# A four-layer model on one core: another order of TensorE's work in layer 3's attention

**Profile.** One profiled execution on the slowest core, in us unless ns is written; L12 is line 12 of the kernel. 1 busy time (PEld: TensorE's weight loads), 2 busy tenths in 40 slices (PEclk: granted clock), 3 DMA queues, 4 the chain that ended last, 5 costly groups with the idle time before them and its releaser, 6 DMA issues. The chain is left out here.

```text
span 2165.1 us, 30741 instructions
## 1 busy us (share of the span) xinstructions
PE 2027.3 (94%) x9509; PEld 1152.1 (53%) x9510; DVE 1189.9 (55%) x3849; ACT 712.0 (33%) x1202; POOL 417.6 (19%) x611
## 2 busy tenths in 40 slices
PE   7999999899979699999899899995999899999899
PEld 4444444455545366666544444443666577777644
DVE  1446365687747478888501355423333577777433
ACT  1111111254512146666600122110223355555510
POOL 1000001113325212222321122203443100000050
PEclk9999999999999779999999999997999699999999
DMA  7030110112127758888752355379544477777572
GB/s 298 0 121 0 59 47 13 59 69 81 59 90 184 171 91 137 135 130 136 178 217 97 117 156 168 118 252 270 155 143 144 80 131 130 132 137 132 150 274 92
DMA packets 144875, 278.94 MB, mean 129 GB/s; under 512 B 56973, under 2 KB 67350, under 8 KB 131895
## 3 DMA queue, kind: packets, MB, share of 16 engines
q1 hardware_dynamic: 129942, 233.36, 42.7%
q0 software_dynamic: 6560, 21.50, 3.7%
q10 hardware_dynamic: 8272, 22.88, 3.0%
HBM read 188.22 MB, written 85.26 MB: 126 GB/s over the span
## 5 line engine op out<-in xcount | busy, mean ns | idle before, releaser
L2067 DVE CUSTOM_DVE_ANT_0 g_MS<-g_pX,g_MASK 128x256 f32<-128x256 f32 (+3 forms) x512 | 231.1, 489 | 78.7 <-PE g_pX L2126 74.3
L2067 DVE CUSTOM_DVE_ANT_0 d_MS<-d_pX,d_MASK 128x256 f32<-128x256 f32 (+3 forms) x512 | 228.7, 489 | 52.7 <-PE d_pX L2126 45.1
L2015 ACT ACTIVATE g_PT<-g_pS 128x1024 f32<-128x1024 f32 (+1 forms) x192 | 166.0, 882 | 75.3 <-PE g_pS L2142 74.2
L1815 PE MATMUL f_pA<-f_W,f_XT 128*128 128x512 f32 x384 | 175.8, 600 | 5.9 <-PEq L44 5.9
L2015 ACT ACTIVATE d_PT<-d_pS 128x1024 f32<-128x1024 f32 (+1 forms) x192 | 162.2, 882 | 57.8 <-PE d_pS L2139 57.7
L2126 PE MATMUL d_pX<-d_KS,d_QS 96*128 96x256 f32 (+3 forms) x512 | 158.5, 384 | 16.0 <-DVEq L2059 13.5
L2126 PE MATMUL g_pX<-g_KS,g_QS 96*128 96x256 f32 (+3 forms) x512 | 156.2, 379 | 7.2 <-DVEq L2059 4.4
L2139 PE MATMUL g_pS<-g_QS,g_KS 104*128 104x256 f32 (+3 forms) x512 | 135.9, 345 | 0.5 <-ACT g_PT L2015 0.2
L2126 PEld LDWEIGHTS d_pX<-d_KS,d_QS 96*128 96x128 f32 x512 | 86.3, 199 | 84.0 <-issue 39.9
L2042 POOL TENSOR_SCALAR_AFFINE_SELECT d_PT<-d_PT 128x512 f32<-128x512 f32 x128 | 81.2, 636 | 257.3 <-ACT d_PT L2015 216.3
L2126 PEld LDWEIGHTS g_pX<-g_KS,g_QS 96*128 96x128 f32 x512 | 89.0, 200 | 71.2 <-issue 48.8
(11 more groups left out here) (381 smaller groups left out, 3377.0 us busy)
## 6 DMA issues: line engine op xcount, KB each, us to landing
d_QS<-c_q SPq DMA_DIRECT2D x64, 256.0 KB, 4.4
d_KS<-c_k SPq DMA_DIRECT2D x128, 128.0 KB, 5.7
g_QS<-f_q SPq DMA_DIRECT2D x64, 256.0 KB, 4.4
g_KS<-f_k SPq DMA_DIRECT2D x128, 128.0 KB, 5.6
m_W<-in_w SPq DMA_DIRECT2D x12, 1024.0 KB, 15.0
j_ys<-j_Y SPq DMA_DIRECT2D x48, 256.0 KB, 3.3
f_v<-f_V SPq DMA_DIRECT2D x4, 1088.0 KB, 4.6
g_V<-f_v SPq DMA_DIRECT2D x32, 136.0 KB, 2.3
```

The lines of the kernel that those rows point to most:

```text
L1815: ins = pe.matmul(pA[:, t % 2, m, 0:width], XT[b % 2][:, c, t * P:(t + 1) * P], W[:, c, at:at + width], start=(c == 0), stop=(c == KC - 1))
L2015: act.activation(PT[i % 2][:, heads[0]:heads[-1] + 1, OFF[j]:OFF[j] + N], scores_of(u), ACT.Exp, scale=SCALE).then_inc(exp_ready, 1)
L2067: ins = dve.tensor_tensor_reduce(MS[:, u % (2 * GH), e * N:(e + 1) * N], maxima_of(i * TOPS, u)[:, e], MASK[:, S - N:S], 1.0, -BIG, ALU.ad ...
```

**Old kernel.**

| what | before |
|---|---|
| device time, median of 3 (lowest to highest) | 2168.45 us (2163.29 to 2171.45) |
| the profiled execution's own time | 2166.75 us |
| its span in the profile | 2165.1 us |
| TensorE matmuls busy, of the span | 2027.3 us (94%) |
| VectorE busy | 1189.9 us (55%) |
| ScalarE busy | 712.0 us (33%) |
| layer 3's value products (1024 matmuls), first and last start | 1726.2 and 2047.3 us |

**Task.**

```python
def _L3_attn_ref(x, wq, wk, wv, wo):
    B, T, C = x.shape
    n_head = 32
    h = C // n_head
    ...
    q, k, v = (proj(wq), proj(wk), proj(wv))
    sin, cos = _rope_tables(T, h, x.dtype)
    q = _apply_rope(q, sin, cos)
    k = _apply_rope(k, sin, cos)
    scores = jnp.einsum('bnth,bnsh->bnts', q, k) * (1.0 / math.sqrt(h))
    causal = jnp.tril(jnp.ones((T, T), dtype=bool))
    scores = jnp.where(causal, scores, -jnp.inf)
    attn = jax.nn.softmax(scores, axis=-1)
    out = jnp.einsum('bnts,bnsh->bnth', attn, v)
    out = out.transpose(0, 2, 1, 3).reshape(B, T, C)
    return jnp.einsum('btc,dc->btd', out, wo)
```

**Modification.**

```diff
-                    if u == 2 and from_group(n, 1):
+                    if u == (2 if select else 4) and from_group(n, 1):
                         out_rows(n)
...
+                if select:
...
+                else:
+                    pe.wait_ge(m_loaded[i % 2], 16 * (2 * r + i // 2 + 1))
+                    score_unit(i, n, 0)
+                    score_unit(i, n, 1)
+                    if ahead:
+                        pe.wait_ge(loaded[i2], 16 * NL * (r + (i + 2) // NBUF + 1))
+                        if isinstance(n, int) and n < 2:
+                            pe.wait_ge(ones_set[i2], 2)
+                    beside((0, 1))
+                    score_unit(i, n, 2)
+                    beside((2,))
+                    if more(n, 1):
+                        turn_maxima(n + 1)
+                    beside((3,))
+                    score_unit(i, n, 3)
+                    beside((4, 5))
+                    if behind:
+                        values_of((0, 1, 2, 3))
+                    beside((6, 7))
+                    score_unit(i, n, 4)
+                    beside((8,))
+                    score_unit(i, n, 5)
+                    beside((9, 10))
+                    if behind:
+                        turn_out(n)
```

More of the change, by code:

```diff
@@ L2193, in beside @@
                         tops(i2, n + 2, units)
[L2195 to L2221, removed]
@@ L2222, in turn @@
-                beside((9,))
-                score_unit(i, n, 5)
-                beside((10,))
+                if select:
[5 more added lines that the diff above has]
+                            pe.wait_ge(ones_set[i2], 2)
+                    beside((0,))
+                    score_unit(i, n, 1)
+                    if behind:
+                        values_of((0,))
+                    beside((1,))
+                    score_unit(i, n, 2)
[5 more added lines that the diff above has]
+                    if behind:
+                        values_of((1,))
+                    beside((4, 5))
+                    if behind:
+                        values_of((2, 3))
+                    beside((6, 7))
+                    score_unit(i, n, 4)
+                    beside((8,))
+                    if behind:
+                        turn_out(n)
+                    beside((9,))
+                    score_unit(i, n, 5)
+                    beside((10,))
+                else:
+                    pe.wait_ge(m_loaded[i % 2], 16 * (2 * r + i // 2 + 1))
+                    score_unit(i, n, 0)
+                    score_unit(i, n, 1)
+                    if ahead:
+                        pe.wait_ge(loaded[i2], 16 * NL * (r + (i + 2) // NBUF + 1))
+                        if isinstance(n, int) and n < 2:
+                            pe.wait_ge(ones_set[i2], 2)
+                    beside((0, 1))
+                    score_unit(i, n, 2)
+                    beside((2,))
+                    if more(n, 1):
+                        turn_maxima(n + 1)
+                    beside((3,))
+                    score_unit(i, n, 3)
+                    beside((4, 5))
+                    if behind:
+                        values_of((0, 1, 2, 3))
+                    beside((6, 7))
+                    score_unit(i, n, 4)
+                    beside((8,))
+                    score_unit(i, n, 5)
+                    beside((9, 10))
+                    if behind:
+                        turn_out(n)
```

**After the run.** Change in run time: +0.41%.

The changed kernel takes 2179.76 us (median of 5, 2174.65 to 2181.33) against 2168.45 us (median of 5): ratio 1.0041, 95% interval 1.0024 to 1.0058. It is slower by 5 to 13 us.

What follows compares the result with a forecast made beforehand. The prediction took TensorE's order of work to bound the kernel, with VectorE not far behind. Saving -0.45 plus waits +0.6 gave +0.15 us a turn, over 31 turns about +4 us: 2172 us, range 2154 to 2188.

Steps and rivals of the forecast that it cites:

- TensorE's order of work bounds it, and no engine behind it is far off.: Layer 3's attention: TensorE busy in all 100.00 us of a sample, VectorE in 77.32; a turn lasts 10.49 us.
- Three blocks become one, TensorE saves 0.4 to 0.55 us a turn: Value products in column tiles: each block's entry and exit costs 0.2 to 0.3 us; merging saves 12 to 17 us over 31 turns.
- New waits of 0.5 to 0.7 us: Waits a turn at the sixth maxima unit, for VectorE, and the third score unit, for its exponential (0.1 to 0.2 us).
- Without a pause: VectorE, from the last two maxima units to the sixth unit's start: busy 5.6 to 5.8 us, TensorE wanting it after about 5.2.
- The later copy of the sums and the last transposes have slack.: Copy of the sums and output transposes, now later in the turn: claimed to have slack, with no term in the sum.
- The sum, +0.15 us a turn and +4 us in all.: Layer 3's turn: saving -0.45 plus new waits +0.6 us, over 31 turns; no difference, slightly on the slow side.
- the two named waits: In layer 3's turn: the sixth maxima unit's wait for VectorE and the third score unit's for its exponential, together 0.5 to 0.7 us.
- The way to the other side: VectorE keeps up, its waits hide behind weight loads, full saving stands: about 2154 us; faster by over 0.5% had chance 0.23.

**Why the prediction was right, and which of its terms were off.**

**The main cause.** The time got longer because the new order feeds VectorE unevenly, and TensorE then waits for VectorE: in a traced turn these waits come to 0.51 us, more than the 0.38 us that TensorE saves elsewhere; a wait for an exponential (0.10 us) and longer turns where the loop comes round (0.05 us on average) make up the rest of the 0.29 us. That VectorE's speed decides is shown by an experiment on both orders. When VectorE's reductions of layer 3 were cut to half of their columns, the changed order's disadvantage of 0.29 us a turn (10.78 against 10.48) became an advantage of 0.08 us (10.32 against 10.39), and the two kernels took 2158.22 and 2158.45 us.

How the order starves VectorE is read from the traces. TensorE runs the one value block in 2.28 us, but VectorE can be fed ahead of it with only two score-maxima units, as `pX` has two halves; it reduces them in about 1 us and idles 2.1 us. What it missed it must make up in the rest of the turn, where the maxima units now stand closer together. Two runs bear this out. All value products in one block, done alone in the kernel before, took a turn from 10.48 to 10.89 us and the kernel to 2184.01 us (ratio 1.0075, 1.0056 to 1.0094). And in the new order with three value blocks, moving one value tile from ahead of two maxima units to behind them took a turn from 11.08 to 10.78 us, with the same instructions on TensorE.

**The parts depend on each other.** Along one path they add up so: from the kernel before (10.48 us a turn) the value block alone gives +0.41 us (10.89). Two score units first, with the fourth maxima unit ahead of the fourth score unit and the transposes of the maxima behind the third maxima unit, give -0.23 us (10.66, the changed kernel with its outputs and copy put back). Outputs last with the later copy give +0.12 us (10.78). Along another path the block costs nothing: the new order with three value blocks already takes 10.78 us, +0.30 us, and merging them leaves it there. So neither the block nor the order of the rest can be called the one culprit: each costs the whole loss of 0.29 us or more when it is made first. The traces show what they share, maxima units that come in bunches with long stretches between them. How much of the three-block kernel's +0.30 us is VectorE's was not tested by lightening VectorE in it; TensorE's weight loads waited there for exponentials (23.8 us in 290 us) nearly as long as for VectorE (26.9 us).

**Step by step.**

- *"TensorE's order of work bounds it, and no engine behind it is far off."* Right, and the second half is what mattered: VectorE was busy 77.32 us of 100 before.
- *"Three blocks become one, TensorE saves 0.4 to 0.55 us a turn"* (0.45 in the sum). Somewhat too much: from start to next start the value products went from 2.53 to 2.28 us, -0.25 us, and all stretches that no new wait touches gave another -0.13 us: 0.38 us.
- *"New waits of 0.5 to 0.7 us"* (0.6 in the sum), from VectorE without a pause up to the sixth maxima unit, and from the exponential ahead of the third score unit (0.1 to 0.2 us). The places were right, the size somewhat too large: 0.47 us. The third score unit and the wait of the third maxima unit behind it give +0.22 us. About 0.10 us of that is the exponential's, for the unit still took 0.63 us in place of 0.53 when VectorE was lightened; the rest is VectorE's. The fifth and sixth maxima units give +0.25 us, VectorE's. "Without a pause" was not exact: VectorE idled 0.24 us ahead of the first maxima unit, which now comes behind two score units.
- *"The later copy of the sums and the last transposes have slack."* This is the step that missed; the term was put at nothing and measured 0.19 us. The last two maxima units, now side by side, take 0.85 us in place of 0.71, for the second waits for VectorE; and five turns, every fourth in the loop, are longer by 0.2 to 0.3 us, 0.05 us a turn on average. With outputs and copy put back both are gone; the wait ahead of the third maxima unit then grew by about 0.1 us, so that the turn fell by 0.12 us. Nor has the copy slack once VectorE is light: the stretch still took 0.84 us, for there the transposes wait for the copy.
- *The sum, +0.15 us a turn and +4 us in all.* Measured +0.29 us a turn in the steady part, about 8 us over 28 such turns, +7.6 us in the profile from layer 3's first score matmul on, and +11.3 us between the medians (5 to 13 by the interval). Of the 13.0 us between the two profiled spans, 5.4 us lie ahead of layer 3, where the programs are the same. In the sum, the saving was too large by 0.07 us and the two waits too large by 0.13 us, which nearly cancel; the missing 0.19 us made the forecast too small. The sign was right, and the time of 2179.76 us lies inside the range of 2154 to 2188, which is wide: it runs from 14 us below the time before to 20 us above it. That the time fell into it says little; that the two named waits came where they were expected says more.
- *The way to the other side, that VectorE keeps up and the kernel takes 2154 us.* It did not; and even with VectorE lightened the changed order came to 10.32 us a turn and not to the 10.03 us that the full saving would have meant. By that kernel's waits, exponentials and the copy of the sums limit it next.

The saving of 0.25 us itself is of the kind that the Trainium skill describes, TensorEngine Tiling (Array Packing), section Key Properties: changing the tiling mode, and not just the tile, drains TensorE. The trace agrees as far as it goes: two changes into the column tiles and two out of them fewer, 0.25 us less.

A busy share would have misled here: VectorE fell from 77 to 74 us in 100, and TensorE went only from 100.0 to 99.6. The Trainium skill says in Perfetto Trace Analysis, section Optimizing Scalar/DVE Operations, that ScalarE and VectorE may cause bubbles on other engines even when they aren't saturated. This case has both: VectorE 74% busy, and TensorE's maxima units waiting for it 72 times in 290 us where it had been 28.

**What to carry to other kernels.**

When one engine feeds another through two buffers, ask of every stretch of the first that gives the second nothing to do whether the buffers cover it: here a 2.3 us block stood against 1 us of buffered reductions. Count for a merged block not only what its owner saves (0.25 us) but how long each engine behind it goes unfed (2.1 us), then follow that engine's chain through the rest of the turn: if work and idle time together come near to the turn, the merge can cost more than it saves (+0.41 us in the old order).

Cutting the block up again is no cure by itself. In the new order three pieces took 11.08 or 10.78 us a turn, depending on where the first stood, and one block 10.78 us. What counts, by these runs, is how the feeding units are spread over the whole turn. A longer idle time of an unsaturated engine in one lump, with fewer waits in number, is the sign to look for. And test two parts of a change along more than one path before you give either the blame.

**What was not expected of the hardware.**

With the output transposes as the last work of a turn, every fourth turn of the loop is longer. The loop body holds four turns, and the long ones are the first of the body each time that the loop comes round. The timeline after, at the end of an ordinary turn (1813 us) and at the end of the body (1888 us):

```profile
1813.10 0.63 PE L2176 MATMUL g_pM<-g_ident,g_OV 128*128 128x128 f32 x4
...
1813.49 0.48 PE L2139 MATMUL g_pS<-g_QS,g_KS 104*128 104x512 f32 x1
...
1888.44 0.62 PE L2176 MATMUL g_pM<-g_ident,g_OV 128*128 128x128 f32 x4
...
1889.04 0.19 PEld L2139 LDWEIGHTS g_pS<-g_QS,g_KS 104*128 104x128 f32 x1 [0.21 <-ACT g_PT L2015]
```

From the transposes to the next score matmul it is 0.60 us where the loop comes round and 0.39 us elsewhere. The exponential named as the releaser had ended by 1888.84 us, and this score unit needs one that ended earlier still, so it is hardly the cause. In the four kernels that end their turn with the transposes (the changed one, its two variants with three value blocks, and the one with VectorE lightened) the long turns are there; in the four that end it with the last maxima unit no turn is longer for the loop's coming round. That the loop's branch is exposed there fits, but no run isolated it: it stays open.
